# Four units in flight in the first stage, with the dt chain in a step of its own, three homes for u and gate, and a new order of work

### What does this kernel compute?

```python
xc, z = split(xn @ W_in)                     # 256 -> 2 x 512
u = silu(causal_conv4(xc))                   # four taps along the sequence, per channel
dt_raw, B_raw = split(u @ W_x)               # 512 -> 2 x 16
d = clip(softplus(dt_raw @ W_dt + b_dt), 1e-4, 1.0)
ub = u * (B_raw @ W_Bp)
h[t] = h[t-1] * (1 - d[t]) + ub[t]           # scan along the sequence
x = x + ((h + D_param * u) * silu(z)) @ W_out
x = x + real(ifft(fft(normalize(x)) @ w)) + bias
```

### What does the change do?

The pipeline gets a fourth unit in flight. In step s, A = s is projected and convolved up to u; D = s - 1 has xp, dt, the exponential, the clamp, the logarithm and the decay; B = s - 2 has b, the scan, the gate and the whole output product; C = s - 3 has the first residual and the Fourier layer. There are eleven steps. To hold this, u and gate get a third buffer each (in place of the setup matrices of the Fourier layer, and of the raw projection weights), dec and xp get a second, and the lists of all engines are written in a new order, with several helpers split by chunk. The turns of the shared PSUM banks follow the new order. The product of the Fourier matrix moves from step 0 to step 1. The arithmetic is the same. Cut to the core:

```diff
@@ -110,9 +110,9 @@
...
-        dft = sb("dft", [P, 3, DK, DM])
-        wf = sb("wf", [P, 2, DK, DM])
-        at = sb("at", [P, 2, DK, DM])
+        setup = sb("setup", [P, 7 * DK * DM])
+        dft, wf, at = (setup[:, i * DK * DM:(i + n) * DK * DM].rearrange("p (f k n) -> p f k n", f=n, k=DK)
+                       for i, n in ((0, 3), (3, 2), (5, 2)))
...
@@ -133,12 +133,14 @@
...
-        u_all = [sb(f"u{i}", [P, NC_, UT]) for i in range(2)]
-        gate_all = [sb(f"gate{i}", [P, NC_, UT]) for i in range(2)]
-        dec = sb("dec", [P, NC_, UT])
+        u_all = [sb(f"u{i}", [P, NC_, UT])[:, :, :] for i in range(2)]
+        u_all.append(setup[:, 0:NC_ * UT].rearrange("p (c n) -> p c n", c=NC_))
+        gate_all = [sb(f"gate{i}", [P, NC_, UT])[:, :, :] for i in range(2)]
+        gate_all.append(w_in[:, :, :].rearrange("p k (c n) -> p (k c) n", n=UT))
+        dec_all = [sb(f"dec{i}", [P, NC_, UT]) for i in range(2)]
         state = sb("state", [P, NC_, UT])
         ub = [sb(f"ub{i}", [P, UT]) for i in range(2)]
-        xp = sb("xp", [P, UT], F32R)
+        xp_all = [sb(f"xp{i}", [P, UT], F32R) for i in range(2)]
...
@@ -221,14 +223,14 @@
         s_fa = sem("second_residual_added")
         s_pass = sem("waits_passed")
-        STEPS = UNITS_M + 2
+        STEPS = UNITS_M + 3
         zb_turns, narrow_turns = [], []
         for s in range(STEPS):
-            A, B, C = s, s - 1, s - 2
-            zb_turns += [("dt", B, c) for c in range(NC_)]
-            zb_turns += [("z", A, 0), ("z", A, 1), ("b", B, 0), ("b", B, 1)]
-            zb_turns += [("z", A, 2), ("z", A, 3), ("b", B, 2), ("b", B, 3)]
-            narrow_turns += [("t2", C, 0), ("t2", C, 1), ("f", C, 0), ("f", C, 1), ("w", A, 0)]
+            A, D, B, C = s, s - 1, s - 2, s - 3
+            zb_turns += [("b", B, 0), ("b", B, 1), ("z", A, 0), ("z", A, 1), ("b", B, 2),
+                              ("b", B, 3), ("dt", D, 0), ("dt", D, 1), ("dt", D, 2), ("dt", D, 3),
+                              ("z", A, 2), ("z", A, 3)]
+            narrow_turns += [("w", D, 0), ("t2", C, 0), ("t2", C, 1), ("f", C, 0), ("f", C, 1)]
         zb_turns = Turns([who for who in zb_turns if live(who[1])])
         narrow_turns = Turns([who for who in narrow_turns if live(who[1])])
@@ -363,17 +365,19 @@
...
-            norm1(1)
             for s in range(STEPS):
-                A, B, C, N = s, s - 1, s - 2, s + 1
-                decay(B)
+                A, D, B, C, N = s, s - 1, s - 2, s - 3, s + 1
+                norm1(N)
                 norm2(C)
                 gated(B, 0)
                 gated(B, 1)
                 fourier_bias(C)
-                norm1(N + 1)
+                gated(B, 2)
+                decay(D, 0)
                 carry(N)
-                gated(B, 2)
+                decay(D, 1)
+                decay(D, 2)
+                decay(D, 3)
...
@@ -448,6 +447,7 @@
...
                     pe.wait_ge(s_wl, 2)
+                    pe.wait_ge(s_lo1, u * DK + DK)
...
@@ -457,14 +457,15 @@
...
+                pe.wait_ge(s_xpl, u + 1)
                 bank_free(zb_turns.before(("b", u, c)))
-                pe.matmul(zb_of("b", u, c)[:], w_bp_s[:, c * P:(c + 1) * P], xp[:], start=True,
+                pe.matmul(zb_of("b", u, c)[:], w_bp_s[:, c * P:(c + 1) * P], xp_all[u % 2][:], start=True,
...
@@ -538,39 +537,43 @@
...
-            turn1(0)
+            turn1(0, 0)
+            turn1(0, 1)
             for s in range(STEPS):
-                A, B, C, N = s, s - 1, s - 2, s + 1
-                dt_of(B, 0)
-                dt_of(B, 1)
-                out_of(C, 2)
-                dt_of(B, 2)
-                dt_of(B, 3)
+                A, D, B, C, N = s, s - 1, s - 2, s - 3, s + 1
+                b_of(B, 0)
+                b_of(B, 1)
                 xc_of(A, 0)
                 xc_of(A, 1)
-                out_of(C, 3)
-                z_of(A, 0)
-                z_of(A, 1)
-                b_of(B, 0)
-                b_of(B, 1)
-                xc_of(A, 2)
-                xc_of(A, 3)
                 if s == 0:
                     pe.wait_ge(s_bc, 1)
                     fourier_at()
+                if s == 1:
+                    pe.wait_ge(s_ws, 16 * 8)
+                    fourier_matrix()
+                z_of(A, 0)
+                z_of(A, 1)
+                xp_of(D)
+                turn2(C, 0)
+                b_of(B, 2)
+                b_of(B, 3)
                 out_of(B, 0)
+                xc_of(A, 2)
+                turn2(C, 1)
+                dt_of(D, 0)
+                xc_of(A, 3)
+                dt_of(D, 1)
                 out_of(B, 1)
-                turn2(C)
+                dt_of(D, 2)
+                dt_of(D, 3)
+                fourier(C, 0)
+                fourier(C, 1)
                 z_of(A, 2)
                 z_of(A, 3)
-                b_of(B, 2)
-                b_of(B, 3)
-                fourier(C)
-                turn1(N)
-                if s == 0:
-                    pe.wait_ge(s_ws, 16 * 8)
-                    fourier_matrix()
-                xp_of(A)
+                turn1(N, 0)
+                turn1(N, 1)
+                out_of(B, 2)
+                out_of(B, 3)
...
@@ -596,31 +599,32 @@
...
+                if u == 2 and c == 0:
+                    act.wait_ge(s_fp, 4)
+                if u >= 3:
+                    act.wait_ge(s_y, (u - 3) * NC_ + c + 1)
...
@@ -631,40 +635,42 @@
...
+                if u == 2 and c == 0:
+                    act.wait_ge(s_wl, 2)
+                if u >= 3:
+                    if c < NC_ - 1:
+                        act.wait_ge(s_out, (u - 3) * (NC_ - 1) + c + 1)
+                    else:
+                        act.wait_ge(s_or, (u - 2) * 2)
...
+            def xp_high(u):
+                if not live(u):
+                    return
+                act.wait_ge(s_w, u + 1)
                 if u >= 2:
-                    if c < NC_ - 1:
-                        act.wait_ge(s_out, (u - 2) * (NC_ - 1) + c + 1)
-                    else:
-                        act.wait_ge(s_or, (u - 1) * 2)
-                nc.scalar.activation(gate_all[u % 2][:, c, :], zb_of("z", u, c)[:], ACT.Silu).then_inc(s_sz, 1)
-
-            def silu_u(u, c):
-                if not live(u):
-                    return
-                act.wait_ge(s_conv, u * NC_ + c + 1)
-                nc.scalar.activation(u_all[u % 2][:, c, :], u_all[u % 2][:, c, :], ACT.Silu).then_inc(s_u, 1)
-
-            def xp_high(u):
-                if not live(u):
-                    return
-                act.wait_ge(s_w, u + 1)
-                if u >= 1:
-                    act.wait_ge(s_b, u * NC_)
-                nc.scalar.copy(xp[:], narrow_of("w", u, 0)[:]).then_inc(s_xph, 1)
+                    act.wait_ge(s_b, (u - 1) * NC_)
+                nc.scalar.copy(xp_all[u % 2][:], narrow_of("w", u, 0)[:]).then_inc(s_xph, 1)
...
-                    act.wait_ge(s_scan, (u - 1) * NC_ + c + 1)
-                nc.scalar.activation(dec[:, c, :], zb_of("dt", u, c)[:], ACT.Exp, bias=b_dt[:, c:c + 1]).then_inc(s_exp, 1)
+                if u >= 2:
+                    act.wait_ge(s_scan, (u - 2) * NC_ + c + 1)
...
@@ -672,23 +678,14 @@
             for s in range(STEPS):
-                A, B, C, N = s, s - 1, s - 2, s + 1
-                for c in range(NC_):
-                    dt_exp(B, c)
+                A, D, B, C, N = s, s - 1, s - 2, s - 3, s + 1
                 if s == 0:
                     act.wait_ge(s_id, 64)
                 own_tap(A, 0)
                 own_tap(A, 1)
-                for c in range(NC_):
-                    dt_ln(B, c)
-                gate_of(A, 0)
-                gate_of(A, 1)
-                silu_u(A, 0)
-                silu_u(A, 1)
-                own_tap(A, 2)
-                own_tap(A, 3)
                 if s == 0:
                     act.wait_ge(s_wd, 16 * 8)
                     nc.scalar.copy(w_dt_s[:], w_dt[:]).then_inc(s_wh, 1)
@@ -697,18 +694,34 @@
+                if s == 1:
+                    act.wait_ge(s_fp, 4)
+                    nc.scalar.copy(fm_hi[:], out_p[0][:, :].rearrange("p (k n) -> p k n", k=DK)).then_inc(s_wh, 1)
+                gate_of(A, 0)
+                normalize1(N)
+                gate_of(A, 1)
                 normalize2(C)
+                xp_high(D)
+                high2(C, 0)
+                dt_exp(D, 0)
+                own_tap(A, 2)
+                high2(C, 1)
+                own_tap(A, 3)
+                dt_exp(D, 1)
+                dt_exp(D, 2)
+                dt_exp(D, 3)
                 gate_of(A, 2)
+                silu_u(A, 0)
+                silu_u(A, 1)
+                high1(N, 0)
+                high1(N, 1)
                 gate_of(A, 3)
-                high2(C)
+                dt_ln(D, 0)
+                dt_ln(D, 1)
+                dt_ln(D, 2)
+                dt_ln(D, 3)
                 silu_u(A, 2)
                 silu_u(A, 3)
-                normalize1(N)
```

(172 more changed lines are left out.)

30 lines of the change are left out of this document (16 added, 14 removed).

### What did one profiled run look like?

The page is one execution under the profiler, slowest core; times in us unless marked ns, Lnnn a source line. Parts: engine busy times, 40 slices in busy tenths (PEclk is TensorE's granted clock), DMA queues, the critical chain, the costliest instruction groups (busy, mean ns, idle before and its releaser), DMA issues. The chain is left out here.

```text
span 2398.7 us, 40746 instructions
## 1 busy us (share of the span) xinstructions
PE 1959.5 (82%) x10708; PEld 1614.4 (67%) x10709; DVE 1472.3 (61%) x3521; ACT 1275.9 (53%) x2914; POOL 673.8 (28%) x868
## 2 busy tenths in 40 slices
PE   6777676469899889989889989889989870899991
PEld 5554554348778777778777778778778740788881
DVE  4665575248777877777877777877777853122222
ACT  4444452147667666667666667667667630333330
POOL 1222232223332332332332333333332315000005
PEclk9888898689999999999999999999999985999996
DMA  8200000032422422422332332332422204333224
GB/s 185 87 1 1 0 1 0 27 93 49 97 71 45 100 69 46 98 71 44 92 72 51 85 79 49 85 80 49 94 69 49 45 4 183 96 107 118 83 87 151
DMA packets 87732, 168.70 MB, mean 70 GB/s; under 512 B 18903, under 2 KB 62712, under 8 KB 86264
## 3 DMA queue, kind: packets, MB, share of 16 engines
q1 hardware_dynamic: 73096, 152.83, 25.5%
q0 software_dynamic: 3072, 8.39, 1.1%
q10 hardware_dynamic: 11376, 5.41, 0.9%
HBM read 134.21 MB, written 21.89 MB: 65 GB/s over the span
## 5 line engine op out<-in xcount | busy, mean ns | idle before, releaser
L1167 POOL TENSOR_SCALAR probs<-probs,recip 128x128 f32<-128x128 f32 (+7 forms) x512 | 381.6, 747 | 946.7 <-DVE recip L1397 946.1
L1305 ACT ACTIVATE probs<-scores,low 128x128 f32<-128x128 f32 (+7 forms) x512 | 381.4, 745 | 141.5 <-DVE low L1392 78.1
L1392 DVE CUSTOM_DVE_ANT_0 scores<-scores,near 128x128 f32<-128x128 f32 (+7 forms) x512 | 390.2, 762 | 20.3 <-PE scores L1220 13.1
L1313 ACT CAST pt_hi<-turned 128x512 fp32r<-128x512 f32 (+2 forms) x640 | 333.0, 520 | 130.0 <-PE turned L1230 119.5
L1402 DVE TENSOR_TENSOR pt_lo<-turned,pt_hi 128x512 fp32r<-128x512 f32 (+2 forms) x640 | 385.1, 607 | 17.8 <-ACT pt_hi L1313 15.3
L1230 PE MATMUL turned<-ident,probs 128*128 128x128 f32 x2304 | 386.5, 277 | 6.7 <-DVE pt_lo L1402 6.4
L1249 PE MATMUL outs<-pt_hi,v 128*128 128x512 f32 (+2 forms) x640 | 286.1, 447 | 86.4 <-DVE o_t L1408 56.7
L1230 PEld LDWEIGHTS turned<-ident,probs 128*128 128x128 f32 x2304 | 287.8, 142 | 60.0 <-DVE pt_lo L1402 18.2
L1219 PE MATMUL scores<-k_hi,q 128*128 128x512 f32 (+2 forms) x768 | 286.8, 373 | 23.1 <-issue 14.7
L1220 PE MATMUL scores<-k_lo,q 128*128 128x512 f32 (+2 forms) x768 | 266.4, 354 | 0.0
L1250 PE MATMUL outs<-pt_lo,v 128*128 128x512 f32 (+2 forms) x640 | 237.2, 371 | 0.0
(11 more groups left out here) (240 smaller groups left out, 3602.0 us busy)
## 6 DMA issues: line engine op xcount, KB each, us to landing
weights<-in_w_moe SPq DMA_DIRECT2D x41, 2048.0 KB
k_hi<-k_hi SPq DMA_DIRECT2D x96, 256.0 KB, 2.9
k_lo<-k_lo SPq DMA_DIRECT2D x96, 256.0 KB, 4.3
w_raw<-in_w_qkv SPq DMA_DIRECT2D x16, 768.0 KB, 4.6
near<-bias_rows SPq DMA_DIRECT2D x64, 128.0 KB, 2.1
q_swap<-q SPq DMA_DIRECT2D x32, 256.0 KB, 4.9
q<-q SPq DMA_DIRECT2D x32, 256.0 KB, 4.2
q<-q_swap SPq DMA_DIRECT2D x32, 256.0 KB, 3.0
```

What stands on the lines that cost most here:

```text
L1167: nc.gpsimd.tensor_scalar(rows[:], rows[:], recip[:, n:n + 1], 1.0, ALU.mult, ALU.mult).then_inc(s_nm, 1)
L1305: nc.scalar.activation(probs[g][r][:], scores[n % 2][:, 0:width], ACT.Exp, bias=low[:, n:n + 1], scale=-1.0, accum_out=total[:, n:n + 1]). ...
L1313: nc.scalar.copy(hi[:, cols], turned[m % 2][:, out]).then_inc(s_th, 1)
L1392: nc.vector.tensor_tensor_reduce(cols, cols, near[n // NB][:, SEQ - width:], 1.0, 3.0e38, ALU.add, ALU.min, low[:, n:n + 1]).then_inc(s_lo ...
```

### How long did it take before?

| what | value |
|---|---|
| time, median of three runs | 2401.16 us |
| the profiled execution, its time | 2400.59 us |
| its span in the trace | 2398.7 us |
| mean granted TensorE clock, of full speed | 0.915 |
| first stage: last VectorE instruction ends at | 435.2 us |
| first cast of xp, last cast of xp (one for each unit) | 48.3 us, 383.9 us |
| busy in 193 to 241 us: TensorE, VectorE, ScalarE, GpSimd | 37.46, 28.09, 22.08, 10.71 us |
| share of the span: TensorE, VectorE, ScalarE, GpSimd | 82%, 61%, 53%, 28% |

### Faster or slower?

Run time went down by 5.2%.

The changed kernel takes 2276.86 us (median of 4 runs, 2271.98 to 2280.99), against 2402.05 us for the kernel before (4 runs, 2395.89 to 2407.32). The ratio is 0.9479, with a 95% interval of 0.9449 to 0.9509: 125 us faster. The profiled execution took 2278.23 us, with a span of 2276.3 us and a mean granted clock of 0.929.

What follows compares the result with a forecast made beforehand. The prediction took waits between engines to bound the first stage, with TensorE's 32.54 us as a step's floor once they were hidden. Saving 76 us less 9 us for one more step gave 67 us, so 2334 us, range 2304 to 2372 us.

Steps and rivals of the forecast that it cites:

- the floor: In a step of the first stage: with the waits hidden, TensorE's busy time of 32.54 us is the least length.
- the seven intervals: Between the eight xp casts in the first stage: each falls from 47.9 to 37 us, 76 us saved in all.
- the waits that stay: In each first-stage step: 4.5 us left for a fourth ScalarE table load, VectorE's strict order and stretches at lower clock.
- The step about the mechanism: In a first-stage step: TensorE's waits of 4.28, 3.60 and 3.17 us sit in one chain, cut at xp and dt.
- the price of one more step: In the first stage: one more step in which the pipe fills and drains costs 9 us, an estimate.
- the way from the last cast to the end of the stage: End of the first stage, from 383.9 to 435.2 us in the kernel before: no gain expected.

### Why was the prediction right in direction and wrong in size?

**Main cause of the outcome.** Each part of the change takes away one set of waits, and either part alone, as tried, keeps TensorE standing; both together all but empty the step. A step is the time from one cast of the tile xp to the next, and a full step is one with all units in the pipe. In full steps TensorE waited 14.6 us before, 14.2 us with the fourth unit alone (2415.54 us, 13 us slower than before), 11.5 us with the new order alone (2364.57 us, 38 us faster), and 1.4 us with both (2276.86 us, 125 us faster). A full step went from 50.3 to 29.6 us: 13.2 us of it are waits that are gone, and 7.5 us are TensorE's own work, which fell from 35.7 to 28.2 us for the same matmuls as the granted clock, 0.81 to 0.93 in the full steps before, rose to 1.00.

**The step that failed: the floor.** The prediction said that with the waits hidden "TensorE's 32.54 us is the floor of a step". That busy time was read in a stretch in which TensorE also stood still, at a granted clock of 0.93; the neighbouring stretch, with 34.57 us at 0.86, was quoted beside it and should have been read as a warning that the figure moves with the clock. TensorE's work takes 28.2 us. That the waits make the difference was shown by giving VectorE more work in the changed kernel: the same list of matmuls, made to wait 10.7 us in a step, took 32.5 us at granted clocks of 0.84 to 0.88. The mis-sized floor is 4.3 us in a step, or about 30 us over the seven intervals between the eight casts. Two spacings in the kernel before show the two levels of the clock: matmuls of 512 columns start 0.23 us apart between 321 and 324 us, where the granted clock is 1.00 (320 to 330 us), and 0.43 us apart around 354 us, where it is 0.66 on average (352 to 357 us). The Trainium skill, TensorE: Matmul & The Clock Gate, section "What's actually happening", gives the array two states, 1.2 GHz when it has been idle and 2.4 GHz when it has been busy; these spacings agree.

**The floor that held was VectorE's.** The prediction had it in hand, and used it only as one reason for waits on top of TensorE's floor: it read VectorE busy for 29.97 us in a step. In the changed kernel VectorE is busy for 29.28 and 29.55 us of the full steps of 30.47 us, and for 28.28 and 27.95 us of those of 28.78 and 28.83 us, in which it no longer makes a coming unit's statistics and TensorE is just as full. Those statistics are 1.72 us of its list, and the step is longer by 1.7 us where they stand, while TensorE's busy time stays within 28.16 to 28.38 us.

**The second mis-sized term: the waits that stay.** The prediction left 4.5 us of waits in a step, for a fourth table load on ScalarE and for VectorE's strict order; 1.4 us stayed on average, 2.1 to 2.2 us in the longer steps and 0.6 to 0.7 us in the shorter. The fourth table load is there (four of 1.28 us in a step), but no engine on the path waits for it. This is another 22 us over seven intervals. The seven intervals were forecast to give 76 us and gave 140.8 us; of the 64.8 us between, floor and waits make some 52 us, and the other 13 us lie in the three intervals in which the pipe fills or drains, which are shorter than a full step (21.7, 26.7 and 27.8 us).

**The step about the mechanism was half right.** The prediction put all the waits of TensorE in one chain, from xp by way of dt, exp, clamp, log, decay and scan to the output product, cut by the dt chain's own step. With that step alone, in the old order, waits on the same instructions stayed: 4.29 us for a gate that GpSimd took up only after the next unit's statistics, 2.78 us for other gates, 2.29 us for the second residual. They came from where calls stood in the lists. The chain itself showed as a cost once the order was repaired: with the new order and three units, the first decay came 12.4 us after the cast of xp, and TensorE stood for 9.02 us behind it; about 5 of the 12.4 us were again a place in a list, the logarithm behind two convolution taps. The prediction did count on both parts ("and puts other tiles' work between producer and user"), so its direction held.

**Right: the price of one more step.** It was forecast at 9 us; the first cast of xp came 5.8 us later, and the way from the last cast to the end of the stage, forecast to show no gain, grew by 1.3 us, 7.1 us in all.

**Not forecast:** the rest of the program, with the same code, took 11.2 us more in this pair of traces. With the new order alone, the fourth unit alone and the added VectorE work it took 1958.5, 1971.0 and 1957.2 us, and four runs of the kernel before lie 11.4 us apart, so such differences come without the change; what makes them is open.

**Left open:** which of the moves in the new order matter most, whether another order of three units would do better than the one that was tried (one with the logarithm ahead of the taps, say), and whether the third buffer of u is needed. In the changed kernel it is VectorE that has no slack worth the name: 13.6 us of added work lengthened a step by 12.6 to 14.0 us, and 1.72 us of statistics by 1.7 us. What more work on TensorE would cost was not tried.

### What carries over to other kernels?

In a pipeline of fixed lists on several engines, waits of two kinds can hide each other: a dependency inside a step, and calls that stand in the wrong place of a list. Test each repair together with the other before it is dropped; here one alone lost 13 us, one gave 38, and both gave 125. When waits are to be removed, do not take TensorE's busy time between the waits as the floor: look at the granted clock of the stretch, and work the floor out from matmuls in a stretch at 1.00. Then look at the next fullest engine: here VectorE's 29.3 to 29.6 us of work in the longer steps lay above TensorE's 28.3 to 28.4 us, and it was the floor that held.

### What did the runs show of the hardware?

VectorE's clamp, a tensor_scalar of 128x512 on SBUF, takes 0.43 us alone (at 264.21 us in the kernel with the new order and three units) and took 1.51 us where it fell on a multiplication of GpSimd. VectorE's and GpSimd's timelines in the trace after:

```profile
172.38 1.51 DVE L791 TENSOR_SCALAR dec<-dec 128x512 f32<-128x512 f32 x1
...
171.94 1.67 POOL L331 TENSOR_TENSOR gate<-gate,ub 128x512 f32<-128x512 f32 x1 [5.25 <-DVE ub L825]
```

The clamp ended at 173.89 us, just after the multiplication (173.61 us). With the new order and three units it went both ways: four decays on GpSimd took 4.16 us and two scans on VectorE 3.10 us where they overlapped, against 2.38 us for four decays in the trace after and 2.45 us for two scans later in the same step, where no scan met a decay. The Trainium skill, GPSIMD Engine Reference, section "1. Specifications", says that GpSimd's SBUF interfaces are shared with VectorE, with contention for instructions of VectorE that use two ports or have two inputs in SBUF. The scan, with decay and input in SBUF, agrees; the clamp has one input, and whether it uses two ports no run here shows. What the order of work puts side by side on these two engines is thus part of its price: VectorE's clamps took 0.69 us on average in two full steps after, 0.26 us more than alone, or about 1 us in a step, on the engine that sets the longer steps.
